# Weight splitting moved from ScalarE to GpSimd, and the last batch's sums from GpSimd to VectorE

**Profile.** How to read it: one execution, slowest core, us unless ns; L and a number is a source line. 1 busy time by engine, 2 the same in 40 slices (tenths; PEclk the granted TensorE clock), 3 DMA queues, 4 the chain that set the end, 5 groups by cost and what they waited for, 6 DMA issues and landing times.

```text
span 1133.5 us, 23797 instructions
## 1 busy us (share of the span) xinstructions
PE 1018.6 (90%) x6896; PEld 600.7 (53%) x6897; DVE 753.4 (66%) x2081; ACT 622.3 (55%) x1063; POOL 532.2 (47%) x544
## 2 busy tenths in 40 slices
PE   3998799999999999999999469999999899999994
PEld 1544444545545445454454246656666566666662
DVE  4876685786767867777576427633335688888885
ACT  3975765937748559376473413222323566665664
POOL 2034037455474464654735714654433345545554
PEclk9999899999999999999999689999999999999997
DMA  9878858999997576774997589999898999999991
GB/s 264 273 177 222 254 119 187 307 200 241 307 197 240 113 177 187 168 206 119 200 339 200 162 163 204 241 243 222 201 197 192 207 251 237 251 236 236 237 233 54
DMA packets 376748, 239.85 MB, mean 212 GB/s; under 512 B 316496, under 2 KB 320592, under 8 KB 376016
## 3 DMA queue, kind: packets, MB, share of 16 engines
q1 hardware_dynamic: 354256, 167.08, 65.2%
q0 software_dynamic: 22400, 71.62, 19.6%
HBM read 73.00 MB, written 94.87 MB: 148 GB/s over the span
## 4 chain that ended last, share of the span: by engine, by line
DVE 28%; issue 18%; POOL 17%; SPq 12%; DMA 8%; PE 7%; ACT 6%; ACTq 1%; DVEq 1%; POOLq 0%
POOL slot_lists L602 10%; SPq L409 6%; DVE u L1284 4%; DVE yl L1276 4%; PE h_ps L1491 3%; DVE yo L1314 3%; POOL x L633 3%; DMA stage<-in_L_ffn_w 3%; DMA sT<-slot_lists 3%; DVE y L959 3%; SPq L391 2%; PE y_ps L1507 2%; ACT junk L836 2%; POOL rstd_c L586 2%; POOL rstd_z L586 2%
## 5 line engine op out<-in xcount | busy, mean ns | idle before, releaser
L1410 PE MATMUL c_ps<-y,p_hi 128*128 128x512 f16 x1024 | 305.6, 380 | 16.1 <-ACT ctxn L704 14.7
L1491 PE MATMUL h_ps<-sT,w_hi 128*128 128x256 f16 x1216 | 207.3, 276 | 23.5 <-DMA sT<-slot_lists 20.1
L1390 PE MATMUL s_ps<-yT 128*128 128x512 f16 (+3 forms) x1152 | 205.3, 331 | 24.5 <-DMA yT<-y 19.6
L1410 PE MATMUL c_ps<-y,p_lo 128*128 128x512 f16 x512 | 194.5, 380 | 0.0
L1491 PE MATMUL h_ps<-sT,w_lo 128*128 128x256 f16 x608 | 167.5, 276 | 0.0
L1410 PEld LDWEIGHTS c_ps<-y,p_hi 128*128 128x128 f16 x1024 | 96.6, 98 | 131.7 <-ACT ctxn L704 24.1
L1390 PEld LDWEIGHTS s_ps<-yT 128*128 128x128 f16 x1152 | 103.4, 99 | 102.8 <-issue 22.3
L821 ACT ACTIVATE h<-h_ps,b_col 128x256 f32<-128x256 f32 x152 | 63.5, 469 | 161.6 <-PE h_ps L1491 161.3
L704 ACT ACTIVATE ctxn<-c_ps,off_c,rstd_c 128x512 f32<-128x512 f32 x64 | 49.6, 775 | 174.7 <-DVE off_c L903 174.7
L1491 PEld LDWEIGHTS h_ps<-sT,w_hi 128*128 x1216 | 117.3, 99 | 48.7 <-issue 28.7
L602 POOL DMA_INDIRECT slot_lists<-z,slot x112 | 126.3, 1128 | 34.3 <-issue 29.2
(11 more groups left out here) (199 smaller groups left out, 1686.9 us busy)
## 6 DMA issues: line engine op xcount, KB each, us to landing
yl<-lower_sum SPq DMA_DIRECT2D x38, 520.0 KB, 4.2
xres<-in_L_attn_x SPq DMA_DIRECT2D x64, 256.0 KB, 2.8
y<-in_L_attn_x SPq DMA_DIRECT2D x7, 2048.0 KB, 10.1
stage<-in_L_ffn_w SPq DMA_DIRECT2D x16, 512.0 KB, 5.4
split_weights<-parts_w SPq DMA_DIRECT2D x16, 512.0 KB, 3.7
slot_lists<-pad SPq DMA_DIRECT2D x15, 520.0 KB, 13.2
lower_sum<-pad SPq DMA_DIRECT2D x8, 520.0 KB, 13.9
w_hi<-split_weights SPq DMA_DIRECT2D x2, 2048.0 KB, 9.6
```

The source lines that it names most:

```text
L1390: last = pe.matmul(row[:, lo:hi], yT[:, l, mine], yT[:, r, lo:hi], start=(k == 0 and i == 0), stop=(k == KD - 1 and i == 2))
L1410: last = pe.matmul(c_ps[t % 3][:, :], l[:, j, rows], y16[:, par, j, r:r + D], start=(j == 0 and i == 0), stop=(j == T - 1 and i == 2))
L1491: last = pe.matmul(into, l, sT[c % 6][:, :, kk, :], start=(k == 0 and i == 0), stop=(k == KD - 1 and i == 2))
```

**Timings so far.**

| what | value |
|---|---|
| time, median of 3 | 1137.22 us (1135.96 to 1139.91) |
| profiled execution: time, span | 1135.31 us, 1133.5 us |
| TensorE, VectorE, ScalarE, GpSimd busy | 90%, 66%, 55%, 47% |
| TensorE busy in 28 to 56 us | 27.59 of 28 us, granted clock 1.00 |
| TensorE busy in 85 to 113 us | 24.78 of 28 us, 0.94 |
| TensorE busy in 113 to 142 us | 22.94 of 29 us, 0.88 |
| TensorE busy in 600 to 640 us | 30.09 of 40 us, 0.90 |
| TensorE busy in 640 to 680 us | 23.75 of 40 us, 0.75 |
| VectorE busy in 600 to 640 us | 19.39 of 40 us |
| split_weights<-parts_w, store of 512 KB, issue to landing | median 3.7 us |

**Task.**

```python
x = x + layernorm(attention(layernorm(x)))        # x is (8, 1024, 512) f32; scores = y y^T, softmax over axis 1
# then, on xt = layernorm(x).reshape(8192, 512), 8 experts, top 2 each:
gates = jax.nn.softmax(xt @ gate_w, axis=-1)
topk_g, topk_i = jax.lax.top_k(gates, 2)
tok_w = topk_g.sum(axis=-1)
sel = (topk_i[:, :, None] == jnp.arange(8)[None, None, :]).any(axis=1)
h = jax.nn.gelu(jnp.einsum('nd,edh->enh', xt, w1) + b1[:, None, :], approximate=False)
y = jnp.einsum('enh,ehd->end', h, w2) + b2[:, None, :]
out = jnp.einsum('end,ne,n->nd', y, sel.astype(x.dtype), tok_w)
x = x + layernorm(out.reshape(x.shape))
```

**Change tried.** The high parts of the weights are made by GpSimd (a multiply with WSCALE), which also issues the stores and all but the first six loads. The first six loads are issued at the start by SyncE, into six places: four in the second half of y16, unused until batch 1's parts are written there, and two in stage. In the last batch VectorE adds x1 ahead of its statistics, the load of the next input is issued ahead of the expert loads, and the scatters of batch 6 stand at other tiles.

```diff
+            early_w = y16[:, 1, :, :].rearrange("p t c -> p (t c)").bitcast(F32)
...
-        SPLIT_ROW = [{1: 0, 2: 1, 3: 2, 4: 3, 5: 4, 6: 5}, {2: 11, 3: 12, 4: 13, 5: 14, 6: 15}]
-        SPLIT_TILE = {1: 6, 3: 7, 5: 8, 6: 9, 7: 10}
+        SPLIT_ROW = [{1: 0, 2: 1, 3: 2, 4: 3, 5: 4, 6: 5, 7: 6}, {1: 12, 2: 13, 4: 14, 5: 15}]
+        SPLIT_TILE = {1: 7, 3: 8, 5: 9, 6: 10, 7: 11}
+        PLACES = 6
+        def piece_place(i):
+            if i < PLACES:
+                return i, 1
+            return (0, 2) if i == 6 else (4 + i % 2, i // 2 - 2 + i % 2)
+        NEXT_THERE = {0: 6, 5: 7, 4: 8, **{i: i + 2 for i in range(7, STAGES - 2)}}
...
# SyncE
+                    if last and t < T - 2:
+                        next_x(m, t)
                     if last and t == 2:
...
-            for i in range(2):
-                load_weights(i)
+            for i in range(PLACES):
+                load_weights(sp, i)
             sp.dma_start(gate[:, :, :], gate_w.rearrange("(k p) e -> p k e", p=P)).then_inc(const_dma, 16)
...
# GpSimd
-            SEND_LAST = {2: (0,), 3: (1,), 4: (2, 3), 5: (4,), 6: (5, 6), 7: (7,)}
+            SEND_LAST = {2: (0,), 3: (1, 2), 4: (3,), 5: (4, 5), 6: (6,), 7: (7,)}
+            def weights_high(i):
+                k, times = piece_place(i)
+                if i < PLACES:
+                    pool.wait_ge(w_in[i], 16)
+                else:
+                    pool.wait_ge(w_more[k], 16 * (times - 1))
+                if i >= 2:
+                    pool.wait_ge(w_out[i % 2], 16 * (i // 2))
+                pool.tensor_scalar(parts_w[:, i % 2, 0, :], weights_at(i), WSCALE, None, ALU.mult).then_inc(whi_done, 1)
+            def keep_weights(i):
+                second_w, e = divmod(i, E)
+                pool.wait_ge(wlo_done, i + 1)
+                pool.dma_start(split[:, second_w, :, e, :], parts_w[:, i % 2, :, :]).then_inc(w_out[i % 2], 16)
+                if i in NEXT_THERE:
+                    load_weights(pool, NEXT_THERE[i])
             def batch(b, h, par):
+                if is_first(b):
+                    weights_high(0)
+                    weights_high(1)
+                    for i in range(2):
+                        keep_weights(i)
+                        if i == 0:
+                            weights_high(2)
+                if b == 1:
+                    weights_high(12)
+                    weights_high(13)
+                    keep_weights(12)
+                    keep_weights(13)
                 if not is_last(b):
                     power(rstd_x[:, :], var_x[:, :], ln1_var, b + 1, ln1_rstd)
+                if is_first(b):
+                    for i in range(3, 7):
+                        weights_high(i)
+                        keep_weights(i - 1)
                 if b == 1:
+                    weights_high(14)
+                    weights_high(15)
+                    keep_weights(14)
+                    keep_weights(15)
...
                 for t in range(T):
+                    if is_first(b) and t == 0:
+                        keep_weights(6)
+                    if is_first(b) and t in SPLIT_TILE:
+                        keep_weights(SPLIT_TILE[t])
...
+                    if not is_last(b):
+                        pool.wait_ge(ctxn_done, m + 1)
...
+                        pool.tensor_tensor(x1[:, t % 2, :], xres[:, t % 2, :], ctxn[:, t % 2, :], ALU.add).then_inc(x1_done, 1)
+                    if is_first(b) and t + 1 in SPLIT_TILE:
+                        weights_high(SPLIT_TILE[t + 1])
...
# ScalarE
+                if q == 1 and t == 0:
+                    act.wait_ge(wlo_done, 7)
                 act.activation(y16[:, par, t, 0:D], y[:, par, t, :], ACT.Copy).then_inc(yhi_done, 1)
...
-                    if b < 2 and j in SPLIT_ROW[b]:
-                        weights_high(SPLIT_ROW[b][j])
...
-                    if is_first(b) and t in SPLIT_TILE:
-                        weights_high(SPLIT_TILE[t])
...
# VectorE
+            def x1_last(m, t):
+                dve.wait_ge(ctxn_done, m + 1)
+                dve.wait_ge(xres_in[t % 2], 16 * (m // 2 + 1))
+                dve.wait_ge(z_done, m - 1)
+                dve.tensor_tensor(x1[:, t % 2, :], xres[:, t % 2, :], ctxn[:, t % 2, :], ALU.add).then_inc(x1_done, 1)
             def z_step(m, t):
+                if m >= NT - T:
+                    x1_last(m, t)
                 dve.wait_ge(x1_done, m + 1)
```

More of the change, by code:

```diff
@@ L268, in attention_then_experts @@
         need_step = sem("need_step")
-        w_in = [sem(f"w_in{i}") for i in range(2)]
+        w_in = [sem(f"w_in{i}") for i in range(6)]
+        w_more = {i: sem(f"w_more{i}") for i in (0, 4, 5)}
         w_out = [sem(f"w_out{i}") for i in range(2)]
@@ L292, in attention_then_experts, with weights_at, load_weights @@
         STAGES = 2 * E
-        SPLIT_ROW = [{1: 0, 2: 1, 3: 2, 4: 3, 5: 4, 6: 5}, {2: 11, 3: 12, 4: 13, 5: 14, 6: 15}]
-        SPLIT_TILE = {1: 6, 3: 7, 5: 8, 6: 9, 7: 10}
+        SPLIT_ROW = [{1: 0, 2: 1, 3: 2, 4: 3, 5: 4, 6: 5, 7: 6}, {1: 12, 2: 13, 4: 14, 5: 15}]
[6 more added lines that the diff above has]
+        NEXT_THERE = {0: 6, 5: 7, 4: 8, **{i: i + 2 for i in range(7, STAGES - 2)}}
+        def weights_at(i):
+            k = piece_place(i)[0]
+            return early_w[:, k * KD * H:(k + 1) * KD * H] if k < 4 else stage[:, k - 4, :]
+        def load_weights(eng, i):
+            second_w, e = divmod(i, E)
+            src = (w2[e].rearrange("(m p) d -> p m d", p=P) if second_w
+                   else w1[e].rearrange("(k p) h -> p k h", p=P))
+            eng.dma_start(weights_at(i).rearrange("p (k h) -> p k h", k=MH if second_w else KD),
+                          src).then_inc(w_in[i] if i < PLACES else w_more[piece_place(i)[0]], 16)
         def lg_bank(q):
@@ L348, in _ @@
             sp.dma_start(y[:, 1, :, :], x_v[1]).then_inc(x_in[1], 16)
[L350 to L365, removed]
             def weights_back(dst, second_w, part):
@@ L435, in write_pads, with next_x @@
                                  pad[:, :].unsqueeze(1).broadcast_to([P, SH, ROW])).then_inc(zero_out, 16)
+            def next_x(m, t):
+                sp.wait_ge(x1_done, m + 1)
+                sp.dma_start(xres[:, t % 2, :], xt_v[bass.ds(m + 2, 1)].rearrange("n p d -> p (n d)")
+                             ).then_inc(xres_in[t % 2], 16)
             def batch(b, h, par):
@@ L458, in batch @@
                         write_pads(next(pads, None))
-                if b < 2:
-                    for i in SPLIT_ROW[b].values():
-                        keep_weights(i)
                 for t in range(T):
@@ L485, in batch @@
                             load_meta(g, g)
[L486 to L489, removed]
+                    if not last:
+                        next_x(m, t)
                     if b in (2, 3) and (t == 0 or t >= 5):
                         write_pads(next(pads, None))
-                    if is_first(b) and t in SPLIT_TILE:
-                        keep_weights(SPLIT_TILE[t])
             for t in range(T):
                 turn_y(0, 0, t)
-            for i in range(2):
-                load_weights(i)
+            for i in range(PLACES):
+                load_weights(sp, i)
             sp.dma_start(gate[:, :, :], gate_w.rearrange("(k p) e -> p k e", p=P)).then_inc(const_dma, 16)
@@ L609, in _ @@
             SEND = {3: (0,), 4: (1,), 5: (2,), 6: (3,)}
-            SEND_LAST = {2: (0,), 3: (1,), 4: (2, 3), 5: (4,), 6: (5, 6), 7: (7,)}
-            def batch(b, h, par):
+            SEND_LAST = {2: (0,), 3: (1, 2), 4: (3,), 5: (4, 5), 6: (6,), 7: (7,)}
[9 more added lines that the diff above has]
+            def keep_weights(i):
+                second_w, e = divmod(i, E)
+                pool.wait_ge(wlo_done, i + 1)
+                pool.dma_start(split[:, second_w, :, e, :], parts_w[:, i % 2, :, :]).then_inc(w_out[i % 2], 16)
+                if i in NEXT_THERE:
+                    load_weights(pool, NEXT_THERE[i])
+            def batch(b, h, par):
+                if is_first(b):
[10 more added lines that the diff above has]
+                    keep_weights(13)
                 if not is_last(b):
                     power(rstd_x[:, :], var_x[:, :], ln1_var, b + 1, ln1_rstd)
+                if is_first(b):
+                    for i in range(3, 7):
+                        weights_high(i)
+                        keep_weights(i - 1)
                 if b == 1:
+                    weights_high(14)
+                    weights_high(15)
+                    keep_weights(14)
+                    keep_weights(15)
                     for i in range(2):
@@ L627, in batch @@
                         power(rstd_z[:, t - 1:t], var_z[:, t - 1:t], z_var, m, z_rstd)
[L628 to L634, removed]
+                    if not is_last(b):
+                        pool.wait_ge(ctxn_done, m + 1)
+                        half_batch = T // 2
```

(13 more changed lines are left out.)

**Effect.** Run time went up by 1.7%.

The changed kernel takes 1154.76 us in the median (1153.12 to 1162.66, 4 runs), the kernel before 1136.8 us on the same chip (1135.96 to 1139.91). The ratio is 1.0167, with the interval 1.0116 to 1.0217: the change makes the kernel 18 us slower. The profiled execution has a span of 1153.3 us. Ratios and intervals here use fast executions alone, and only the kernel with the high parts back on ScalarE had others, 1140.86 us and 1337.74 us, the latter at a granted clock of 0.753.

What follows compares the result with a forecast made beforehand. TensorE was taken to set the end except at two places, the turn to the experts and the early batches, both acted on by the change. Sum: 1137 - 14 - 10 + 6 + 6 = 1125 us, range 1114 to 1137.

Steps and rivals of the forecast that it cites:

- the turn to the experts: Turn from attention to experts, last batch: less GpSimd work brings rstd_c and the last scatter sooner; 14 us gained.
- the rows of batch 0: Score rows of batch 0: a weight takes near 7 us against rows of 3.6 us, weights 3 to 6 hold VectorE; 4 to 8 us lost.
- GpSimd now takes such waits; I count 10 us gained: Early batches: ScalarE's wait before a weight and TensorE's waits for `above` move to GpSimd; 10 us gained.
- the gate: Start: four more loads (2 MB) stand before the gate's load, so the first exponential comes 5 to 6 us later.
- The strongest way to the other side: Batches 0 and 1: weights' loop holds VectorE 7 us more in each, clock falls; another 20 us, 1145 us; slower overall 0.12.

**Why the prediction was wrong.**

The prediction was 1125 us, faster by 12, within 1114 to 1137; the kernel took 1154.76 us, slower by 18. Its sum had four terms: 14 us gained at the turn to the experts, 10 us gained in the early batches as ScalarE no longer waits for weights, 6 us lost to a later first exponential, 6 us lost to the weights' loop in the rows of batch 0.

**The main cause of the slower time** is that the weights' high parts are made by GpSimd, in order with its small operations of each tile. Put alone into the kernel before, this move cost 23.5 us (1160.3 us); put back on ScalarE in the changed kernel, it gave back 21 us (1133.82 us). It costs so much through a loop over two engines: x1 and then the high part (2.77 us, where ScalarE took 1.05 us) on GpSimd, the low part (1.2 us) on VectorE, which waits for it, then the statistics of the next tile, rstd_c (the small operation that its norm needs), the norm and the next x1 (the sum of the norm and the input). The last tiles with a weight in them take 9.0 us each, and batch 0's tiles take 59.9 us for 41.8. With stores and loads issued by SyncE again, moving only VectorE's low parts one tile later opened the loop and took the time from 1150.4 to 1135.22 us. The kernel with only the last batch's part of the change took 1125.35 us, 29 us less than the changed one; the high parts account for 21 of these, and the other 8 were not isolated.

**The step that failed** is "GpSimd now takes such waits; I count 10 us gained". ScalarE's waits for weights did go away, but the 10 us did not come. TensorE's wait in batch 1 for `above`, a copy of scores by ScalarE and the wait that the prediction counted here, fell only from 6.8 to 4.4 us, while its waits for the low parts of the exponentials and for the normed context went from 1.4 to 16.1 us and from 5.3 to 13.3 us. The prediction followed the weights' loop through the rows and stopped there. It never laid the high part into the tiles of batch 0, where GpSimd also makes x1 and rstd_c and VectorE waits for the high part ahead of the next statistics. The tiles of batch 0 alone became 18.1 us longer, where a gain stood in the sum.

**Right in mechanism, with its worth in time not settled: the rows of batch 0.** A weight was to take near 7 us in the rows of scores, the store of one being issued only behind the high part of the next, and the loop to cost 4 to 8 us. In the chain of waits the high parts of weights 3 to 6 begin at 55.22, 62.01, 68.11 and 74.23 us, 6.1 to 6.8 us apart, and from the last exponential to tile 0 the batch lost 8.7 us more than before (19.16 for 10.42 us). With stores and later loads issued by SyncE again tile 0 came 8.1 us sooner in the trace; the median was 4.4 us less (1150.4 us), but the ranges of the runs overlap (1147.29 to 1159.72 and 1153.12 to 1162.66), so that step's cost in time is not shown. The high part was taken as 2 us, from twice the length of the sum x1, but that is 2.5 us by x1's own 1.27; it measured 2.77 to 3.45 us.

On the speed of GpSimd, the Trainium skill, in "GPSIMD Engine Reference", section "When to use GPSIMD", advises VectorE for elementwise work and says of operations with one input that GpSimd is "roughly line-rate". This case's trace differs on the second: the high part, with one input, takes 2.77 us for 1024 elements, 2.7 ns each, as slow as x1 with its two inputs (1.27 us for 512, 2.5 ns each). The measurement decides.

**Right for the trace, no gain seen in the time: the gate.** The first exponential was to come 5 to 6 us later, as the gate's load stands behind four more loads of weights, and came 6.7 us later. But with the gate's load put first the kernel took 1156.42 us, no less. With the high parts on ScalarE the first exponential was still 7 us late, and batch 2 began only 3.2 us later than before. Part of that can be the six places: ScalarE waited 8.4 us for loads of weights there, 18.6 us before. How much of the delay goes by itself was not measured apart. A late start is not a term of the sum until the work behind it has been followed to the next point where engines wait for each other.

**Right in mechanism, over-sized: the turn to the experts.** The prediction had 14 us from the shorter queue of GpSimd in the last batch; this part alone, put into the kernel before, took the kernel from 1135.89 to 1125.35 us, 10.5 us. Counted from the last batch's first rstd_c, its last one came 8.5 us sooner (39.2 for 47.7 us) and the last scatter 10.6 us sooner, where 11 and 16 stood in the prediction. x1 itself cost VectorE 0.69 us a tile, against 1.27 us on GpSimd.

**The strongest way to the other side** was named, the weights' loop holding VectorE, 20 us more, 1145 us. It was the right engine to look at, but it was only a larger size of the same loop, with no turn of it laid into the tiles, where most of the loss lay; the measured time was ten us above it.

**What to carry to other kernels.**

An operation moved to an idle engine is costed in every stage in which that engine's order holds something else. Write down one turn of the loop there: what it stands behind, who waits for it, and what stands behind that waiter. A producer and a consumer in the order of two busy engines need a tile of distance between them: with the low parts one tile later, and the stores issued by SyncE in both kernels, the same slow operation on the same engine cost 15 us less. And an engine at 47% busy is no room for work, if it carries small operations that others wait for at once.

**What the runs showed of the hardware.**

VectorE and GpSimd slowed each other in these traces where both worked on large operands in SBUF. In the changed kernel the low part starts at 49.20 us, under a high part that runs from 48.62 us, and takes 2.06 us; at 53.36 us, with GpSimd on nothing large, it takes 1.22 us. The high part took 3.29 us, where its median is 2.77 us. The timelines of VectorE (two lines) and GpSimd (one):

```profile
49.20 2.06 DVE L1047 SCALAR_TENSOR_TENSOR parts_w<-y,parts_w 128x1024 f16<-128x1024 f32 x1
...
53.36 1.22 DVE L1047 SCALAR_TENSOR_TENSOR parts_w<-y,parts_w 128x1024 f16<-128x1024 f32 x1
```

```profile
48.62 3.29 POOL L630 TENSOR_SCALAR parts_w<-y 128x1024 f16<-128x1024 f32 x1 [3.28 <-DMA split_weights<-parts_w]
```

The Trainium skill, in "GPSIMD Engine Reference", section "Specifications", states that GpSimd shares its SBUF interfaces with VectorE, with contention where VectorE's instruction has two SBUF inputs; the trace agrees, as the low part has two (2.06 for 1.22 us). What this is worth in the total was not isolated; it is part of the 23.5 us that the high part's move cost alone.

The store of a weight through GpSimd's queue landed no later than through SyncE's, 3.3 against 3.7 us in the median, but issuing it held GpSimd 0.80 us, where it held SyncE 0.37 us.
